# Eight PSUM banks in one pool: a bank table and a new order of turns for a four-layer transformer kernel

## The chip, the cores and the metric

One core of one Trainium2 chip runs the whole program. The metric is the device time of one execution in microseconds; the engines are TensorE (PE, with its weight loads as PEld), VectorE (DVE), ScalarE (ACT), GpSimd (POOL) and SyncE (SP, which only issues DMAs here). Everything is float32.

## The reference, cut to what matters

Eight batch elements, each 256 tokens of 128 channels, go through four layers of three blocks: self attention, cross attention to a context of 64 tokens of 96 channels, and a feed-forward block. Each block adds its result to x.

```python
h = _ln(x, w, b) * (1 + scale) + shift          # scale, shift from a condition vector
q, k, v = h @ Wq, h @ Wk, h @ Wv                # cross: k, v from the context
p = softmax(q @ k.T * hd ** -0.5)               # per head
x = x + (p @ v) @ Wo + bo
x = x + act(h @ W1 + b1) @ W2 + b2              # feed-forward
```

Layers 0 and 2 have 16 heads of 64 channels (layer 2 with rotary positions), layers 1 and 3 have 16 heads of 8 channels. Nothing crosses from one batch element to another.

## The kernel before

**Two streams.** The eight batch elements are dealt out to two streams, 0 and 1; each stream takes four elements, one after another. An element passes 12 blocks (numbered 0 to 11: self, cross and feed-forward of layers 0 to 3), so block k of a stream is block k % 12 of its element k // 12. Each stream has its own SBUF buffers and semaphores. The streams go through the same blocks, stream 1 about 10 to 20 us behind stream 0.

**Turns.** For each stream and each engine there is a generator (tensor_program, scalar_program, vector_program, gpsimd_program, sync_program). A turn is what it issues between two `yield`s: for TensorE one projection, one group of scores, one set of transposes. `in_turn` (L173) merges the two generators of an engine: the string ORDER[engine] (L75) has one digit for each turn, the stream whose turn comes next. Engines run their queues strictly in this order, so a turn that waits holds up the turns of both streams behind it. The tensor string has 1,758 digits, scalar 1,414, vector 1,966, gpsimd 296, sync 120. Within a stream the order of turns is fixed by the program.

**Banks.** PSUM has 8 banks of 128 x 512 float32. Each stream owns four, named A, B, T and O (L263). A turn that writes a bank first calls `claim` (L414) with the bank's name and with the instruction that will read the result last; claim makes TensorE wait for the reader that the bank's previous claim named. There are 2,340 claims, so 2,340 possible waits, less the first use of each bank. Which name a turn takes is written in the program: scores of a 64-channel head pair take A and B (L718), the transposed probabilities take T twice in a row (L730, `turned`), the values take O.

```python
            def claim(name, sig, *label):
                if name in reader:
                    pe.wait_ge(*reader[name])
                reader[name] = sig.at(*label)
                return b.bank[name]
```

**Self attention with 8-channel heads** (blocks 3 and 9) uses all four names in each of its large turns. `scores(x, ti)` makes four groups of scores at once, 128 x 512 each; VectorE takes row maxima of each (L1214). `maxima_turned` turns the maxima (L425), VectorE adds them to the queries (L1189, L1193), `scores_by_keys(x, kt)` makes the scores again, keys by rows, into the same four banks, and ScalarE exponentiates each (L874, out keys_probs). `values` multiplies with the values (in values_ones). Both score turns claim all four banks before their first matmul. The order within a stream is scores (0,0), (0,1), (1,0), maxima 0, by keys (0,0), scores (1,1), maxima 1, by keys (0,1), values 0, by keys (1,0), (1,1), values 1.

**Names in the profile.** All matmuls have line L422 and all transposes L425, all of ScalarE's activations L874 (helpers); groups are told apart by what they write and read. Buffers are reused: the 8-channel scores read as psum<-values,qT, the scores by keys as psum<-probsT,qT, the 64-channel scores as psum<-keys_probs,qT, and the value projection of layer 2 as psum<-weights,hT.

Of the kernel before, what the change touches and what calls it, by code (L numbers as in the profile page):

```python
# [75 lines left out]
    tensor=("0001110000000001010000111110101101111000110000110110100110101001011010010110100101100010010101010000"  # L76
            "1001111011111110010100000010001101101001111000011011101101011011001010101010101000001010101100111110"
            "1010001000110010101010100101100100100000101110100111001100101111100011101010010110010111000110101001"
            "0001110100010101101010011100111111101111101010000000011100011001111000001110110101111010110101010101"
            "1001000010101111011001010100011010110010111100000100000000011111101011110110001010010101101001011100"  # L80
            "0101101001011010010110000101011010000010011110111111100101000000100010111100011110001010111011010110"
            "1100101010101010100000101010110011111010100010001100101010101001010100110000001011001011011101001011"
            "1101001110010110110001011010101010100010101010001010111011010010101111111011111010010000000111001010"
            "0111100000111011010111101011010101010110010000101011110110010101000110101100101111000000000010000111"
            "1110101110111000110001010110100110101001011001010111000101100010011010010000100111101111111001010000"
            "0010000111110010111000101011101101011011001010101010101000001010101101101110101000100011001010111000"
            "0111000101000000101111010101100100110111010101101010010110010111001010101000001101100010110101101010"
            "0110111111101111101001000000011100011001111000001110110101111010110101010101100100001010111101010101"
            "0100011010110010111100001000001000001111110101110110001010100101101001101001010110010101101001011010"
            "0010101010000010011110111111100101000000100011001101011110001010111011010110110100101010101010000010"  # L90
            "1010110101111001010010001100101010101000111001001000001011111001010100110101110101011010001101101001"
            "1010010101100000110110001011101010110010101111111011111010010000000111000110011110000011101101011110"
            "1011010101010110010000101011110110010101000110101100101111"),
    scalar=("0010000110100100000111000111111000011100001111000011110000111100001111000010101101111001010001011010"
            "1101110100000111111100000000000010111000001011010101111111111001001010000001111101111110000000100000"
            "0001101101111100001111000011110000111100001110011110101110110011111100011001011000010001111111000011"
            "1100000000011101010011110101110101110000010111101000011111000000100010011100110111100001110000111100"
            "0011110000111100001111000011101010111000110001011010110111010000011111110000000000000111100000101101"
            "0101111111111001001010000001111101111110000000100000000111010111110000111100001111000011110000111001"
            "0111010111101011111100001100111001000001111111000011110000000010111000011111010111010111000001101110"  # L100
            "1000011111000001000010011100011111100001110000111100001111000011110000111100001111001011100100101001"
            "1010110111010000011111110000000000001011100000101101001111111111100100101000000111110111111000000010"
            "0000000111100111110001011100001111000011110000101011011101101110011111110000110101100100000111111100"
            "0011110000000100111001001111010111010111000001101110100001111100001010000010110011011110000111000011"
            "1100001111000011110000111100001100111011100011000101101011101001001001111111000000000000110110000010"
            "1101010111111111100100101000000111110111111000000010000000011101011111000101110000111100001111000011"
            "1100011011101110011111110000011101100010000111111100001111000000000111100100111101011101011100000110"
            "11101000011111"),
    vector=("0000010011110100001010110001100110010011110010101001001100101110010101100011011100101000100010011101"
            "1011000110000010111111000001000011111000000001111001110101000001111110000101111111111111110000000000"  # L110
            "0000111111110100001011110000001000101110010000000000001011001011011011001111111011111011100011010101"
            "0010111100010011110001110001111101001110000110000100001111110011111110100001100110110000011100100010"
            "1110010000000011011100010110111111111000111101011111000000001011111010000111111100000011111100000111"
            "1100000011010100011001101000110101101010110001001010111100001110010111010110000000100101110011100110"
            "0000101111110000010000111110000000101110011101010000011111100001101111111111111100000000000000111111"
            "1011000011011100000010001011100100000000000001101010111010011111011111101110110101010100110101110011"
            "0001011010110010011101010101000111100001000101111100111111110001100001101100000111000100101110010000"
            "0000111011000101101111111110001111010111110000000100111110100001111111000000111111000001111100000101"
            "0101000110011001001110101101010010100100101100111100100110100111100000001001100011111001100000101111"
            "1100001000001111100000000111100101011100000111111000011011111111111111000000000000010111111101000011"  # L120
            "0111000000010011110001000000000000101011010101101111011111101011110101010101101010001111010000111100"
            "1001100101111001100100111000000100111111011110111100001100011101000001110010001011100100000000110111"
            "0001011011111111100011110101111100000001001111101000101111110000001111111001001011000001010011001100"
            "0111000101011010101001010100110110010110101100101101011000000010011000111110011000001011111100000001"
            "0011111000000010110110101101000001111110110000111111111111110000000000000101111111001000011111000000"
            "0100101110010000000000000110110111010101101011110111111011101010010011010010111001010111000101010101"
            "1101011100011010000100011101110011111111000001100111010000011100100010111001000000001110110001011011"
            "111111100101011101111100000001001111101000101111110000001111111001"),
    gpsimd=("0101011000001111001100011000000010011111111010000101111100001011110011001010110110000011110011000110"
            "0000000101111111100100000111111000101111001101001101001010001111001100011000000000111111111010000001"  # L130
            "111110001011110011011001010010010011110011000110000000011101111111000000110111100010111100110110"),
    sync=("1000000000111111110000011111100000000010111111110000011111010100000000111111110000011111010000000001"
            "11111111000001111101"),
# [48 lines left out]
def program(nc, t, counts):  # L182

    ctx = ExitStack()
    with ctx:
# [1385 lines left out]
```

## Time and profile before

| | |
|---|---|
| median of 3 runs | 1944.09 us (1935.86 to 1944.86) |
| the profiled execution's own time | 1937.69 us |
| its span, first to last instruction | 1935.8 us |
| PE busy | 1596.0 us (82%) |
| DVE busy | 1264.0 us (65%) |
| ACT busy | 924.6 us (48%) |
| POOL busy | 314.9 us (16%) |
| mean granted TensorE clock | 0.937 of full speed |

Busy is time in which an engine executes; what is left of the span is idle. The profile puts each idle stretch of an engine down to what ended it, the releaser: "<-ACT keys_probs" means that the engine went on when ScalarE had done an instruction that writes keys_probs. If that instruction reads the bank which TensorE wants to write, the wait is for a bank; if it made the operand, the wait is for data. The clock is granted at one of two levels, 2.4 GHz (1.00) or 1.2 GHz (0.50), and a mean lies between.

### The profile page before, as it was taken

The numbers are of one execution on the slowest core, as the hardware profiler recorded it, in microseconds if no ns is written. First come the engines' busy times: TensorE is split into PE (matmuls) and PEld (weight loads), VectorE is DVE, ScalarE is ACT, GpSimd is POOL, SyncE is SP. The second block draws the span as 40 slices with busy tenths as digits, with TensorE's granted clock in tenths as the row PEclk, the third lists the DMA queues.
The fourth block names the chain that finished last, engine by engine and source line by source line (L and its number), as shares of the span: only waits on it lengthen the run. The fifth ranks groups of instructions, "written<-read, shape, count | busy, mean of one in ns | idle before, by whom it ended". The sixth has DMA issues, their size and how long they took to land.

```text
span 1935.8 us, 32429 instructions
## 1 busy us (share of the span) xinstructions
PE 1596.0 (82%) x11588; PEld 1077.5 (56%) x11588; DVE 1264.0 (65%) x3151; ACT 924.6 (48%) x2735; POOL 314.9 (16%) x454
## 2 busy tenths in 40 slices
PE   6997788777899778976899977997779987789767
PEld 5675455553667445654466734665446673556535
DVE  2867578664486748766448665876644866587754
ACT  2743446343574254632457434554245643455434
POOL 1001141310101115021010111502111010241201
PEclk9998999898998999978899989997899997999888
DMA  7000010100000002010000000201000000010000
GB/s 316 1 10 1 1 69 21 56 1 1 7 1 5 1 1 92 7 50 1 1 6 5 6 1 1 88 18 39 1 1 6 1 1 0 20 69 28 28 1 7
DMA packets 23979, 46.89 MB, mean 24 GB/s; under 512 B 4624, under 2 KB 9488, under 8 KB 23056
## 3 DMA queue, kind: packets, MB, share of 16 engines
q1 hardware_dynamic: 23824, 44.83, 6.1%
q8 instruction: 97, 1.59, 0.3%
q14 instruction: 58, 0.48, 0.1%
HBM read 16.50 MB, written 1.05 MB: 9 GB/s over the span
## 4 chain that ended last, share of the span: by engine, by line
PE 58%; DVE 18%; ACT 14%; issue 5%; POOL 2%; DMA 2%; SPq 1%; DVEq 0%; POOLq 0%; ACTq 0%
PE psum_A L422 26%; PE psum_O L422 9%; ACT keys_probs L874 9%; PE psum_B L422 8%; PE psum_T L425 7%; PE psum_T L422 5%; DVE qT L1214 4%; PE psum_A L425 2%; ACT hT L874 2%; ACT qT L874 2%; DVE keys_probs L1284 2%; DVE negmax L1263 1%; DMA weights<-in_fold 1%; POOL rstd L1375 1%; DVE x_normed L1127 1%
## 5 line engine op out<-in xcount | busy, mean ns | idle before, releaser
L1373 POOL TENSOR_SCALAR var_eps<-mean_var 128x2 f32<-128x2 f32 x96 | 20.9, 218 | 1408.4 <-DVE mean_var L1088 1408.1
L874 ACT ACTIVATE keys_probs<-psum_B,negmax 128x64 f32<-128x64 f32 (+1 forms) x512 | 196.2, 405 | 43.9 <-DVE negmax L1303 28.4
L422 PE MATMUL psum_A<-keys_probs,qT 64*64 64x64 f32 (+1 forms) x1024 | 167.8, 336 | 55.7 <-ACT keys_probs L874 29.7
L425 PE MATMUL psum_T<-consts,keys_probs 128*128 128x128 f32 x1152 | 181.7, 287 | 15.8 <-DVE keys_probs L1320 8.4
L425 PEld LDWEIGHTS psum_T<-consts,keys_probs 128*128 128x128 f32 x1152 | 128.6, 144 | 97.2 <-issue 51.9
L422 PE MATMUL psum_B<-keys_probs,qT 64*64 64x64 f32 (+1 forms) x1024 | 169.2, 337 | 0.0
L422 PEld LDWEIGHTS psum_A<-keys_probs,qT 64*64 64x64 f32 (+1 forms) x1024 | 109.4, 184 | 102.5 <-issue 37.8
L874 ACT ACTIVATE hT<-psum_T,mod 128x256 f32<-128x256 f32 x96 | 54.1, 563 | 223.1 <-PE psum_T L425 222.8
L1284 DVE TENSOR_SCALAR keys_probs<-keys_probs,rsums 128x256 f32<-128x256 f32 x512 | 153.9, 364 | 4.5
L422 PE MATMUL psum_A<-values,qT 32*128 32x512 f32 (+1 forms) x192 | 98.3, 611 | 56.1 <-DVE qT L1214 34.9
L422 PE MATMUL psum_O<-probsT,values 128*64 128x256 f32 x1024 | 137.2, 391 | 2.9 <-ACT keys_probs L874 1.8
L422 PE MATMUL psum_A<-hT,weights 128*128 128x256 f32 x384 | 117.3, 433 | 26.9 <-ACT hT L874 25.8
L1273 DVE COPY probsT<-psum_T 128x512 f32<-128x512 f32 x128 | 87.5, 686 | 72.3 <-PE psum_T L425 70.6
L874 ACT ACTIVATE keys_probs<-psum_A,negmax 128x256 f32<-128x256 f32 x256 | 119.5, 480 | 26.3 <-DVE negmax L1263 26.2
L874 ACT ACTIVATE keys_probs<-psum_A 128x512 f32<-128x512 f32 x80 | 48.6, 608 | 150.5 <-PE psum_O L422 149.8
L422 PE MATMUL psum_B<-values,qT 128*128 128x128 f32 (+2 forms) x320 | 119.4, 481 | 0.0
L422 PE MATMUL psum_O<-values,qT 128*128 128x128 f32 (+2 forms) x320 | 117.8, 476 | 0.0
L422 PE MATMUL psum_B<-hT,weights 128*128 128x256 f32 x384 | 110.6, 416 | 1.1 <-DVE qT L1160 0.9
L874 ACT ACTIVATION_READ_ACCUMULATOR keys_probs<-psum_B,negmax 128x1 f32 x512 | 111.3, 217 | 0.0
L422 PEld LDWEIGHTS psum_B<-keys_probs,qT 64*64 64x64 f32 (+1 forms) x1024 | 109.1, 184 | 0.0
L874 ACT ACTIVATE probsT<-psum_T 128x512 f32<-128x512 f32 x144 | 86.5, 603 | 45.6 <-PE psum_T L425 45.5
L874 ACT ACTIVATE qT<-psum_O 128x256 f32<-128x256 f32 x128 | 49.2, 386 | 123.4 <-PE psum_O L422 122.7
(218 smaller groups left out, 4244.4 us busy)
## 6 DMA issues: line engine op xcount, KB each, us to landing
values<-probsT SPq DMA_DIRECT2D x64, 128.0 KB, 2.0
values<-keys_probs SPq DMA_DIRECT2D x64, 128.0 KB, 2.0
keys_probs<-probsT SPq DMA_DIRECT2D x64, 128.0 KB, 2.0
weights<-in_weights SPq DMA_DIRECT2D x1, 3584.0 KB, 11.0
weights<-in_weights SPq DMA_DIRECT2D x1, 2816.0 KB, 12.9
weights<-in_fold SPq DMA_DIRECT2D x1, 2688.0 KB, 18.8
keys_probs<-keys_probs SPq DMA_DIRECT2D x16, 128.0 KB, 2.1
keys_probs<-in_mod_w SPq DMA_DIRECT2D x1, 1408.0 KB, 6.3
```

The lines of the kernel that those rows point to most:

```text
L422: return nc.tensor.matmul(out, lhsT, rhs, start=start, stop=stop)
L425: return nc.tensor.transpose(out, in_, ident[0:n, 0:n])
L874: return nc.scalar.activation(out, in_, func, **kw)
L1127: v.tensor_scalar(b.xn[:, ti, :], x_now[:, ti, :], b.mv[:, ti, 0:1], b.rstd[:, ti:ti + 1], ALU.subtract, ALU.mult).then_inc(*b.dve.mark(k, ...
L1214: v.tensor_reduce(out, b.bank["ABTO"[g]][:, :].rearrange("p (u n) -> p u n", u=2), AXX, ALU.max, negate=True).then_inc(*b.dve.mark(k, "max ...
L1263: v.tensor_reduce(b.nm[:, c:c + 2], b.bank["AB"[ti]][:, :].rearrange("p (h n) -> p h n", h=2), AXX, ALU.max, negate=True).then_inc(*b.dve. ...
L1273: v.tensor_copy(b.pT[:, 1, :], b.bank["T"][:, :]).then_inc(*b.dve.mark(k, "pT", r, 1))
L1284: last = v.tensor_scalar(pr, pr, b.rs[:, c + i:c + i + 1], None, ALU.mult)
L1373: g_.tensor_scalar(b.ve[:, :], b.mv[:, :, 1], EPS[la], None, ALU.add).then_inc(*b.pool.mark(k, "ve"))
L1375: g_.tensor_tensor(b.rstd[:, :], b.ve[:, :], minus_half[:, 0:NT], ALU.pow).then_inc(*b.pool.mark(k, "rstd"))
```

## The change

The four named banks of each stream become a list `banks` of eight. `claim` loses its name and takes the next digit of a new table, BANKS, of 2,340 digits: the bank of this claim. The dictionary `reader` is now one for both streams, so a claim can wait for a reader of the other stream. `place` notes which bank each claim got, and `bank(s, ...)` looks it up where ScalarE and VectorE read. Nothing else of the arithmetic, the tiles, the matmuls, the DMAs or the SBUF buffers changes. The five order strings are new.

```diff
-            b.bank = {n: ctx.enter_context(nc.psum_tensor(f"psum_{n}{s}", [P, 512], F32)) for n in ("A", "B", "T", "O")}
...
+        banks = [ctx.enter_context(nc.psum_tensor(f"psum{i}", [P, 512], F32)) for i in range(8)]
+        place, reader, bank_order = {}, {}, iter(BANKS)
+
+        def bank(s, *label):
+
+            return banks[place[(s,) + label]]
...
-            reader = {}
-
-            def claim(name, sig, *label):
-
-                if name in reader:
-                    pe.wait_ge(*reader[name])
-                reader[name] = sig.at(*label)
-                return b.bank[name]
+
+            def claim(sig, *label):
+
+                i = int(next(bank_order))
+                if i in reader:
+                    pe.wait_ge(*reader[i])
+                reader[i] = sig.at(*label)
+                place[(s,) + label] = i
+                return banks[i]
...
-                        for g in range(4):
-                            claim("ABTO"[g], b.dve, k, "max", x, ti, g)
-                        for g in range(4):
-                            mm(b.bank["ABTO"[g]][:, :], b.q8[quarter(g), x, ti * P:(ti + 1) * P],
+                        into = [claim(b.dve, k, "max", x, ti, g) for g in range(4)]
+                        for g in range(4):
+                            mm(into[g][:, :], b.q8[quarter(g), x, ti * P:(ti + 1) * P],
...
-                        T = claim("T", (b.act, b.dve)[h2], k, "pT", r, h2)
+                        T = claim((b.act, b.dve)[h2], k, "pT", r, h2)
...
-    tensor=("0001110000000001010000111110101101111000110000110110100110101001011010010110100101100010010101010000"
...
+    tensor=("0001110000000000001000111111001000101111110000100101011101110101010101100100100110000010111100010101"
...
+BANKS = (
+    "0123456732546624731031704132561074327014756052305213746521025416031742761403502135240762571362146043"
```

Counted from the strings:

| | before | after |
|---|---|---|
| claims (waits for a bank at most) | 2,340 | 2,340 |
| reuses of a bank whose last user was the other stream | 0 | 1,112 |
| tensor turns that take a bank claimed one or two turns earlier | 296 | 354 |
| changes of stream in the tensor string | 1,017 | 871 |
| in the vector string | 807 | 789 |
| in the scalar string | 515 | 497 |

Measured by how many turns of the other stream lie ahead of it, 990 of the 1,758 tensor turns have moved, by 1.6 turns in the mean and 10 at most; 1,087 of 1,966 vector turns (17 at most) and 666 of 1,414 scalar turns (9 at most) have too. The blocks begin at nearly the same turns as before.

Some tensor turns of block 3 of the second element of each stream (x, ti or kt in brackets), with the bank of each claim and, behind it, how many turns ago that bank was last claimed (* by the other stream):

```
turn  before                                      after
600   s1 v             O10                        s1 scores (0,0)   1:2 4:6* 7:3 0:6*
601   s1 scores (0,0)  A4 B3 T6 O1                s0 by keys (0,0)  5:5 6:2* 3:14 2:8*
602   s0 scores (1,1)  A3 B3 T3 O3                s0 scores (1,1)   1:2* 4:2* 7:2* 0:2*
603   s0 maxima 1      A1                         s1 scores (0,1)   5:2* 6:2* 3:2* 2:2*
604   s1 scores (0,1)  A3 B3 T3 O3                s0 maxima 1       4:2
605   s0 by keys (0,1) A2 B3 T3 O3                s0 by keys (0,1)  0:3 7:3 1:3 5:2*
606   s1 scores (1,0)  A2 B2 T2 O2                s1 scores (1,0)   6:3 4:2* 0:1* 3:3
607   s0 values 0      A2                         s0 values 0       7:2
608   s1 maxima 0      A2                         s0 by keys (1,0)  5:3 1:3 2:5* 4:2*
609   s0 by keys (1,0) A2 B4 T4 O4                s0 by keys (1,1)  0:3* 6:3* 3:3* 7:2
610   s1 by keys (0,0) A2 B4 T4 O4                s1 maxima 0       5:2*
611   s0 by keys (1,1) A2 B2 T2 O2                s1 by keys (0,0)  5:1 4:3* 2:3* 1:3*
612   s1 scores (1,1)  A2 B2 T2 O2                s1 scores (1,1)   0:3* 6:3* 3:3* 5:1
```

In the 64-channel self attention the two `turned` turns of one head pair, which both took T, take two different banks after the change (7 and 4 for the first pair of stream 0 in its second element).

## Rows read from the trace of the kernel before

**Rows 1.** Cores view, and the first part of the page.
```profile
core 0: 1935.8 us, clock 0.937
...
PE 1596.0 (82%) x11588; PEld 1077.5 (56%) x11588; DVE 1264.0 (65%) x3151; ACT 924.6 (48%) x2735; POOL 314.9 (16%) x454
```

**Rows 2.** The span in 40 equal slices, the granted clock in tenths.
```profile
PEclk9998999898998999978899989997899997999888
```

**Rows 3.** The chain of work that ended last, shares by engine.
```profile
PE 58%; DVE 18%; ACT 14%; issue 5%; POOL 2%; DMA 2%; SPq 1%; DVEq 0%; POOLq 0%; ACTq 0%
```

**Rows 4.** Groups of PE instructions: busy us, mean ns | idle before, releasers.
```profile
L425 PE MATMUL psum_T<-consts,keys_probs 128*128 128x128 f32 x1152 | 181.7, 287 | 15.8 <-DVE keys_probs L1320 8.4 <-ACT probsT L874 5.6 <-DVE keys_probs L1284 0.9
...
L422 PE MATMUL psum_A<-keys_probs,qT 64*64 64x64 f32 (+1 forms) x1024 | 167.8, 336 | 55.7 <-ACT keys_probs L874 29.7 <-POOL qT L1389 20.9 <-DVE qT L1160 4.4
...
L422 PE MATMUL psum_A<-values,qT 32*128 32x512 f32 (+1 forms) x192 | 98.3, 611 | 56.1 <-DVE qT L1214 34.9 <-DVE values_ones L1221 12.5 <-ACT keys_probs L874 6.5
...
L422 PE MATMUL psum_A<-probsT,qT 32*128 32x512 f32 x128 | 79.8, 716 | 28.2 <-ACT keys_probs L874 16.8 <-DVE probsT L1193 6.2 <-issue 5.2
...
L422 PE MATMUL psum_T<-weights,hT 128*128 128x512 f32 x48 | 26.6, 637 | 7.2 <-ACT values L874 7.1
...
L422 PE MATMUL psum_A<-keys_probs,hT 128*128 128x256 f32 x64 | 18.4, 411 | 5.3 <-ACT hT L874 2.6 <-ACT keys_probs L874 2.3
```

**Rows 5.** PE's waits in the whole span: us in total, times, longest us.
```profile
PE psum_A L422 <- ACT keys_probs L874: 63.9, 83, 3.7
PE psum_A L422 <- DVE qT L1214: 34.9, 22, 2.3
PE psum_A L422 <- ACT hT L874: 28.5, 48, 0.7
PE psum_T L425 <- DVE x_normed L1127: 27.1, 39, 2.7
PE psum_A L425 <- DVE qT L1214: 21.7, 17, 3.0
PE psum_A L422 <- POOL qT L1389: 20.9, 4, 6.0
```

**Rows 6.** Busy us by stretch: length, PE, PEld, DVE, ACT, POOL, clock, DMA, GB/s.
```profile
512.10:583.70 71.60, 69.77 (x462) 46.78 (x460) 52.32 (x131) 51.79 (x169) 0.00 (x0) 1.00 0.01 1
...
834.60:884.40 49.80, 37.09 (x422) 29.08 (x421) 31.66 (x69) 20.07 (x82) 13.60 (x16) 0.76 0.09 34
...
653.70:709.30 55.60, 42.32 (x328) 20.36 (x326) 30.41 (x72) 24.08 (x50) 3.14 (x6) 0.88 0.00 1
```

**Rows 7.** Timeline of PE, block 3: start us, us, instruction, idle before.
```profile
662.14 0.66 PE L422 MATMUL psum_A<-values,qT 32*128 32x512 f32 x1 [0.94 <-ACT keys_probs L874]
...
665.90 0.41 PE L425 MATMUL psum_A<-consts,qT 128*128 128x128 f32 x2 [2.62 <-DVE qT L1214]
...
667.27 1.06 PE L422 MATMUL psum_B<-values,qT 32*128 32x512 f32 x1
...
670.92 0.66 PE L422 MATMUL psum_A<-values,qT 32*128 32x512 f32 x1 [0.86 <-DVE qT L1214]
...
671.46 0.59 PE L422 MATMUL psum_B<-values,qT 32*128 32x512 f32 x1
...
678.06 0.66 PE L422 MATMUL psum_A<-probsT,qT 32*128 32x512 f32 x1 [1.16 <-ACT keys_probs L874]
...
680.02 0.77 PE L422 MATMUL psum_A<-values,qT 32*128 32x512 f32 x1 [0.82 <-ACT keys_probs L874]
```

**Rows 8.** Timeline of DVE in the same stretch.
```profile
672.05 0.69 DVE L1214 TENSOR_REDUCE qT<-psum_A 128x2 f32<-128x512 f32 x1 [1.28 <-PE psum_O L422]
...
681.67 0.69 DVE L1214 TENSOR_REDUCE qT<-psum_A 128x2 f32<-128x512 f32 x1 [6.01 <-PE psum_A L422]
```

**Rows 9.** Timeline of ACT in the same stretch.
```profile
675.85 0.60 ACT L874 ACTIVATE keys_probs<-psum_A 128x512 f32<-128x512 f32 x1 [1.23 <-PE psum_O L422]
...
681.11 0.72 ACT L874 ACTIVATE keys_probs<-psum_O 128x512 f32<-128x512 f32 x1
```

More of the change, by code:

```diff
@@ L330, in _ @@
             def _(pe):
-                ps = S[0].bank["A"]
+                ps = banks[0]
                 pe.wait_ge(mods_loaded, 32)
@@ L428, in tensor_program @@
                 yield
-                names, left, right, _ = fold_job(s, part)
+                left, right, _ = fold_job(s, part)
                 pe.wait_ge(fold_loaded, 16)
-                banks = [claim(names[u], (b.act, b.dve)[u], "fold", part, u) for u in range(2)]
+                into = [claim((b.act, b.dve)[u], "fold", part, u) for u in range(2)]
                 for c in range(4):
@@ L434, in tensor_program @@
                         rows = slice(64 * u, 64 * u + 64)
-                        last = mm(banks[u][0:CD, c * P:(c + 1) * P], left[rows, c, :], right[rows, c, :])
+                        last = mm(into[u][0:CD, c * P:(c + 1) * P], left[rows, c, :], right[rows, c, :])
                         if c == 3:
@@ L551, in project_out @@
                         if 0 in chunks:
-                            out[ti] = claim(out_banks(blk)[ti], b.dve, k, "x", ti)
+                            out[ti] = claim(b.dve, k, "x", ti)
                         for c in chunks:
@@ L568, in tensor_program @@
                     pe.wait_ge(*b.act.at(k, "hT"))
-                    A = claim("T" if cross else "A", b.dve, k, "q")
+                    A = claim(b.dve, k, "q")
                     for x in range(2):
@@ L601, in returned @@
                         yield
-                        name = "A" if cross else "T"
-                        A = claim(name, b.act, k, "attn")
+                        A = claim(b.act, k, "attn")
                         pe.wait_ge(*b.dve.at(k, "normed"))
@@ L674, in tensor_program @@
                     pe.wait_ge(*b.dve.at(k, "k"))
-                    banks = [claim("ABTO"[c], b.dve, k, "max", c) for c in range(4)]
+                    into = [claim(b.dve, k, "max", c) for c in range(4)]
                     for x in range(2):
@@ L679, in tensor_program @@
                                 rows = slice(64 * half, 64 * half + 64)
-                                last = mm(banks[2 * x + half][:, ti * N:(ti + 1) * N], b.q8[rows, x, ti * P:(ti + 1) * P],
+                                last = mm(into[2 * x + half][:, ti * N:(ti + 1) * N], b.q8[rows, x, ti * P:(ti + 1) * P],
                                           b.k8x_pair[rows, x, :, :])
@@ L692, in tensor_program @@
                     pe.wait_ge(*b.dve.at(k, "q_max"))
-                    banks = [claim("ABTO"[g], b.act, k, "exp", g) for g in range(4)]
+                    into = [claim(b.act, k, "exp", g) for g in range(4)]
                     for x in range(2):
                         for g in range(4):
-                            last = mm(banks[g][:, x * N:(x + 1) * N],
+                            last = mm(into[g][:, x * N:(x + 1) * N],
                                       b.k8x_pair[quarter(g), x, 2 * (g % 2):2 * (g % 2) + 2, :], b.q8[quarter(g), x, :])
@@ L717, in scores_by_rows @@
                             pe.wait_ge(*(b.pool.at(k, "k", p // 2) if rope else b.dve.at(k, "k", p // 2)))
-                        banks = [claim("AB"[h2], b.act, k, "exp", p, h2) for h2 in range(2)]
+                        into = [claim(b.act, k, "exp", p, h2) for h2 in range(2)]
                         for ti in range(NT):
@@ L788, in tensor_program @@
                                 pe.wait_ge(*b.dve.at(k, "k", 1))
[L789 removed]
+                        into = claim(b.dve, k, "sub", half), claim(b.act, k, "exp", half, 1)
                         if rope:
@@ L1180, in vector_program @@
                     for x in range(2):
-                        last = v.tensor_scalar(b.q8[:, x, :], b.bank["T" if kind == "cross" else "A"][:, x * N:(x + 1) * N],
+                        last = v.tensor_scalar(b.q8[:, x, :], bank(s, k, "q")[:, x * N:(x + 1) * N],
                                                vec((la, kind + "_bq"), x), float(np.float32(8.0 ** -0.5)), ALU.add, ALU.mult)
@@ L1253, in vector_program @@
                         out = b.xn[:, :, 64 * x:64 * x + 64].rearrange("p t (h d) -> p t h d", d=8)
-                        last = v.tensor_tensor(out, bank[:, 2 * x:2 * x + 2, :, 0:8],
+                        last = v.tensor_tensor(out, turned_back[:, 2 * x:2 * x + 2, :, 0:8],
                                                rs[:, 2 * x:2 * x + 2, :].unsqueeze(3).broadcast_to([P, NT, 8, 8]), ALU.mult)
```

291 lines of the change are left out of this document (155 added, 136 removed).

## The prediction

> **What bounds the kernel now.** I read the cores view and the first part of the page, the granted clock by slice, the chain, then the groups of TensorE instructions with their idle time, TensorE's waits, the busy time by stretch, and at last the timelines of one stretch of block 3.
>
> TensorE is busy for 1596.0 of 1935.8 us and the others for far less [rows 1], and the chain runs through it for 58% of the span, through VectorE and ScalarE, its readers, for 18% and 14% [rows 3]. So TensorE comes nearest to bounding the kernel, and what can be won is in the 1935.8 - 1596.0 = 339.8 us in which it is idle. The question is which part of that is for a bank.
>
> The groups answer it [rows 4]. The turns below take as operands nothing that the instruction named as releaser makes, so each was let go by the reader of a bank:
> - 8-channel scores (psum_A<-values,qT): maxima still to be taken 34.9, values_ones still to be copied 12.5, exponentials 6.5; 8-channel scores by keys (psum_A<-probsT,qT): exponentials 16.8. Together 70.7 us.
> - 64-channel scores (psum_A<-keys_probs,qT): exponentials 29.7; the transposes (psum_T<-consts,keys_probs): ScalarE's copy of T 5.6; value projection of layer 2 (psum_T<-weights,hT): its own evictions 7.1; folded cross scores (psum_A<-keys_probs,hT): 2.3. Together 44.7 us.
>
> In all 115.4 us, a third of TensorE's idle time. Beside them stand the waits for data, which a bank can't cure: hT 28.5, x_normed 27.1, the maxima that are to be turned 21.7, the rotated queries from POOL 20.9 [rows 5].
>
> By stretch it isn't spread evenly. In block 0 TensorE is busy for 69.77 of 71.60 us, at a clock of 1.00: nothing to win. In the stretch of both streams' block 3 it is busy for 42.32 of 55.60 us at 0.88, VectorE for only 30.41; in block 7 for 37.09 of 49.80 at 0.76 [rows 6]. The timeline of block 3 shows how: the score turns wait 0.94, 0.86, 1.16 and 0.82 us for readers, and the turning of the maxima 2.62 us for data [rows 7], while VectorE starves behind them, 1.28 and then 6.01 us, since its next scores stand in the queue behind turns that wait for ScalarE [rows 8].
>
> **The change part by part.** *Work.* No matmul, read or copy is added or removed, so busy times stay but for the clock. The number of waits stays as well: 2,340 claims before and after. Their semaphores change (the other stream's in 1,112 cases), which costs TensorE's queue nothing more, as each wait was issued before too. Zero, with no cover needed.
>
> *64-channel banks, 44.7 us.* The two transposes of a pair take two banks instead of T twice, and scores find a bank other than those ScalarE is still reading. The readers are not the limit here: over a stretch ScalarE is busy for 51.79 us at most, beside 69.77 of TensorE [rows 6]. What TensorE does next is ready in the other stream. The upper end is all of it, 44.7; the lower end 15, if the next wait is for the probabilities, which come from the same ScalarE and VectorE. I take 0.7 of it: 31.
>
> *8-channel banks, 70.7 us.* Here pooling gives less. A turn needs four banks, so eight banks hold two turns, exactly as two streams with four each did. The gain is only that one stream can have two score turns open at once. The table bears this out: stream 1's scores (0,1) at turn 603 take banks whose exponentials are done, and fill the 2.62 us before the maxima of stream 0 are turned. But turn 602 now takes the four banks that stream 1's scores claimed two turns earlier, so it waits for VectorE's maxima where it waited 0.94 us for ScalarE [rows 7]; and turn 606 takes one bank claimed by the turn right before it. The stalls of 1.16 and 0.82 us stand beside a run of twelve exponentials on ScalarE from 675.85 to 681.11, one starting every 0.48 us [rows 9]: no bank makes ScalarE faster; only its start, after 1.23 us of idle time, can move forward. Upper end 70.7; lower end 0. I take 0.4: 28.
>
> *The order.* It moves 990 tensor turns by 1.6 in the mean. One turn is about 1 us (1596.0 us busy over 1,758 turns gives 0.91), so the typical move is about 1.5 us of TensorE's time and the largest 10 us. It can close waits for data, such as the 21.7 us before the maxima are turned, or open new ones: in the layer-2 self attention stream 0 is let ahead, and stream 1's projections stand up to ten turns later. No DMA is added. SP's 120 turns move in 26 cases; POOL's 296 in 92. Behind a late rotated query stands all of layer 2's scoring; POOL's wait is 20.9 us in 4 cases now [rows 5]. From the rows I can bound it from above by the 21.7 us and from below by as much again lost; I take 0.
>
> *The clock.* 1 - 0.937, doubled, times 1935.8 is 244 us at 1.2 GHz [rows 1], and it falls in slices and stretches with idle time [rows 2, 6]. A group of scores takes 1.06 us there against 0.59 [rows 7]. At TensorE's 82% the low level costs 244 x 0.82 / 2 = 100 us of its time; that is the upper end. Removing 59 of 339.8 us of idle time, 17%, would in proportion take 17 us off. Half of that was hidden by waits for others: 9. The lower end is 0.
>
> Sum: 31 + 28 + 9 = 68 us. Against the profiled execution's own 1937.69 this gives 1869.7. The median of the runs, 1944.09, is 0.33% above that execution, so 1876.
>
> The time goes next to the waits for data on hT and x_normed, and to the readers: VectorE's and ScalarE's idle time shrinks.
>
> **The rivals.** *More than the forecast.* All 115.4 us come back, with some 20 of the waits before the maxima and 25 of the clock: about 160, so 1784. For it: the two streams always have other work, and VectorE is at 65% only. Against: turns 602 and 606, and ScalarE's run of exponentials. Everything above 119 us counts here: 0.12.
>
> *The wait moves from bank to data, nothing is won.* Where the reader that frees the bank is also the one that makes the next operand (maxima, then turned maxima; exponentials, then values), TensorE gets ahead by a turn and waits there instead. Then only the double use of T and of the value banks is worth something, 5.6 + 7.1, at most 25 us with a little of the clock: 1919 to 1944. For it: chained maxima and exponentials in the 8-channel blocks, and 354 turns that take a bank claimed one or two turns earlier, 296 before. Against: 29.7 us of score waits in stretches where the other stream's work is ready. The Trainium skill, "TensorE: Matmul & The Clock Gate", section "HAM oscillation — how this bites in real kernels", tells of a kernel bound by DMA waits in which PSUM double-buffering gave no further gain (125.5 us after 126.6). By that rule this change would leave about 1944; this trace speaks against it, since 115.4 us of TensorE's waits are released by readers of banks. This rival has 0.22, of which 0.07 lie within 0.5% (10 us, about what a measurement of this kernel can tell from no change), and 0.15 at 10 to 25 us of gain.
>
> *Slower by coupling.* One mechanism: a claim waits for the other stream's reader. Streams ran apart before; with 1,112 such reuses, a stream that is later than the table supposes holds the other back, in one queue. Each missed reuse costs what a bank wait costs now, 63.9 us over 83 and 34.9 over 22, about 0.8 to 1.6 us [rows 5]. It eats the forecast gain of 68 once some 60 of the 1,112 miss (5%) and gives a slower kernel by 10 us at about 70. At 100 misses of 1.2 us: 1944 - 68 + 120 = 1996. For it: the moved turns, and turn 606's immediate reuse. Against: the blocks of the two streams begin at nearly the same turns as before. 0.08.
>
> **How the numbers follow.** Forecast, gain 25 to 119 us, 0.58; more 0.12; moved to data 0.22; slower 0.08. Faster by over 0.5%: 0.58 + 0.12 + 0.15 = 0.85. Within: 0.07. Slower: 0.08. The range leaves out the last of the slower cases and the larger gains: 1825 (all 115.4 and little of the clock) to 1935 (a gain of 9).
>
> **What would show it.** TensorE's waits for readers of banks (ScalarE's exponentials, VectorE's maxima, values_ones, the copies of T) fall from 115.4 to about 55; its busy time falls only through the clock, which rises from 0.937 to about 0.945; VectorE's and ScalarE's busy time stays within 1%; block 0 stays near 70 us, the 55.60 us of block 3 shrink by 3 to 5, and the layer-2 stretches shrink most. Waits for hT and x_normed stay or grow. The prediction is wrong if bank waits fall and the span doesn't (moved to data), if many claims now wait on the other stream (coupling), or if waits on POOL's rotated queries grow past 20.9 us through the order.

## The result and the profile after

The changed kernel takes 1817.26 us (median of 4 runs, 1817.06 to 1821.29) beside 1939.97 for the kernel before in the same rounds: ratio 0.9383, 95% interval 0.9357 to 0.9410. That is 6.2% or some 120 us (the medians are 123 apart); forecast were 68, with a range that ended at 1825. The direction was right, the size was too small: the case that came is the rival "more than the forecast", which had 0.12.

The cores view and the first part of the page, after; the rows of before are [rows 1].

```profile
core 0: 1815.5 us, clock 0.954
```
```profile
PE 1541.1 (85%) x11588; PEld 1060.8 (58%) x11588; DVE 1256.6 (69%) x3151; ACT 922.4 (51%) x2735; POOL 316.7 (17%) x454
```

TensorE's idle time fell from 339.8 to 1815.5 - 1541.1 = 274.4 us, 65 less, and its busy time by 55 with the same 11,588 instructions. The clock rose from 0.937 to 0.954: 247 us at 1.2 GHz before and 167 after. The granted clock by slice, beside [rows 2]:

```profile
PEclk9999899898999989998999999998899998999789
```

The shares of the chain, beside [rows 3]: ScalarE's went from 14% to 9%, VectorE's from 18% to 21%.

```profile
PE 60%; DVE 21%; ACT 9%; issue 5%; DMA 2%; POOL 2%; SPq 0%; DVEq 0%; ACTq 0%; POOLq 0%
```

The groups of TensorE's instructions that stood in [rows 4] (all banks are called psum now, so groups that wrote different names have merged: busy us, mean ns | idle before, releasers):

```profile
L452 PE MATMUL psum<-consts,keys_probs 128*128 128x128 f32 x1280 | 186.8, 281 | 16.6 <-DVE keys_probs L1308 10.8 <-DVE keys_probs L1344 4.5 <-ACT keys_probs L898 0.8
L449 PE MATMUL psum<-keys_probs,qT 64*64 64x64 f32 (+1 forms) x2048 | 167.8, 336 | 31.6 <-POOL qT L1413 24.0 <-DVE qT L1184 2.1 <-DVE probsT L1297 2.1
...
L449 PE MATMUL psum<-values,qT 32*128 32x512 f32 (+2 forms) x1024 | 142.8, 518 | 34.3 <-DVE qT L1238 15.2 <-DVE values L1226 10.2 <-ACT keys_probs L898 4.8
...
L449 PE MATMUL psum<-probsT,qT 32*128 32x512 f32 x512 | 79.8, 705 | 17.9 <-DVE probsT L1217 11.3 <-DVE qT L1238 2.8 <-DVE qT L1213 2.0
...
L449 PE MATMUL psum<-weights,hT 128*128 128x512 f32 (+1 forms) x192 | 71.2, 495 | 0.6 <-ACT probsT L898 0.5
...
L449 PE MATMUL psum<-keys_probs,hT 128*128 128x256 f32 x128 | 30.2, 383 | 1.7 <-DVE rsums L1342 1.6
```

The reader is to see what is no longer there. Scores of 64 channels waited 29.7 us for exponentials; now POOL's queries, which are data, are nearly all that is left. Of the double use of T (5.6) and the value banks (7.1) under 1 us each is left. In the 8-channel blocks 15.2 + 4.8 + 2.8 us remain of 70.7. So some 42 us of the 64-channel part and 48 of the 8-channel part stopped being waits for banks.

TensorE's waits, beside [rows 5] (the fourth and fifth line are mostly for banks, the others for data):

```profile
PE psum L449 <- ACT hT L898: 35.1, 55, 0.7
PE psum L452 <- DVE x_normed L1151: 31.7, 41, 1.5
PE psum L449 <- POOL qT L1413: 24.0, 4, 7.5
...
PE psum L449 <- DVE qT L1238: 18.1, 27, 1.8
PE psum L449 <- ACT keys_probs L898: 13.0, 28, 1.1
...
PE psum L452 <- DVE qT L1238: 11.9, 7, 1.7
```

The waits for x_normed grew by 4.6 us and those for POOL by 3.1. Those for hT grew by 2.7 only: before, some of them stood under another bank's name, and 28.5 + 3.9 became 35.1.

```profile
PE psum_T L422 <- ACT hT L874: 3.9, 10, 0.7
```

The wait before the maxima are turned fell, from 21.7 to 11.9. The rows don't tell bank from data where one instruction is both a reader and a maker. So I paired every wait in the program's turns with the end of the instruction that it waits for, and took the later kind: before, 141.8 us for banks and 178.2 for data (some 20 us more are at start-up); after, 38.7 and 216.4. Of 103 us, 38 came back as waits for data and 65 stayed away.

The stretches that answer to [rows 6], cut at the same turns (stream 1's block 0; both streams' block 7; both streams' block 3):

```profile
487.30:548.40 61.10, 58.52 (x421) 41.13 (x420) 47.46 (x119) 46.48 (x158) 0.00 (x0) 1.00 0.01 1
787.60:832.90 45.30, 32.85 (x422) 27.70 (x422) 33.33 (x71) 19.89 (x82) 16.37 (x18) 0.85 0.11 42
612.70:666.10 53.40, 40.55 (x326) 20.49 (x326) 30.27 (x73) 24.85 (x51) 3.34 (x6) 0.88 0.00 1
```

Block 0 was called full at 69.77 busy of 71.60 us. The two stretches end at the same turn of stream 0, but stream 1 begins later now, so that the second one holds 421 instructions instead of 462 and their lengths don't compare. From the start of the block to the start of the next one a stream spends 77.4 us in the mean, against 82.3 before (309.6 and 329.0 over the four elements), so there was something to win in block 0. Block 7 went from 49.80 to 45.30 us with the clock from 0.76 to 0.85, block 3 from 55.60 to 53.40 with the clock unchanged.

The turns 602 to 606 of block 3, whose timeline before is in [rows 7]; first TensorE, then VectorE:

```profile
620.90 2.03 PE L449 MATMUL psum<-values,qT 32*128 32x512 f32 x16 [1.31 <-DVE qT L1238]
624.66 0.41 PE L452 MATMUL psum<-consts,qT 128*128 128x128 f32 x2 [1.73 <-DVE qT L1238]
...
627.44 2.09 PE L449 MATMUL psum<-values,qT 32*128 32x512 f32 x8 [1.03 <-DVE qT L1238]
```
```profile
622.03 3.68 DVE L1238 TENSOR_REDUCE qT<-psum 128x2 f32<-128x512 f32 x6 [0.75 <-PE psum L449]
...
629.51 2.48 DVE L1238 TENSOR_REDUCE qT<-psum 128x2 f32<-128x512 f32 x4 [1.63 <-PE psum L449]
635.50 0.42 DVE L1213 TENSOR_TENSOR qT<-qT,psum 128x256 f32<-128x256 f32 x1 [3.51 <-PE psum L452]
```

Stream 0's scores (1,1) at 620.90 wait 1.31 us for maxima, as the table had it: the bank of stream 1's scores, 0.94 us before for exponentials. Behind them stream 1's scores (0,1) go out in one run with them (16 instructions), VectorE has eight banks to read instead of four, and its longest idle stretch is 3.51 in place of 6.01 us [rows 8].

### The profile page after: what moved, and what is told of

The parts are those of the page before. It is cut to its first block, busy times and chain, and to the rows that moved or that the text cites. A ratio compares the mean times of both kernels' runs of the same rounds, so it can differ in the third digit from the quotient of the medians.

```text
span 1815.5 us, 32429 instructions
## 1 busy us (share of the span) xinstructions
PE 1541.1 (85%) x11588; PEld 1060.8 (58%) x11588; DVE 1256.6 (69%) x3151; ACT 922.4 (51%) x2735; POOL 316.7 (17%) x454
## 4 chain that ended last, share of the span: by engine, by line
PE 60%; DVE 21%; ACT 9%; issue 5%; DMA 2%; POOL 2%; SPq 0%; DVEq 0%; ACTq 0%; POOLq 0%
PE psum L449 51%; PE psum L452 9%; ACT keys_probs L898 5%; DVE qT L1238 5%; DVE keys_probs L1308 2%; ACT hT L898 1%; DVE negmax L1287 1%; ACT qT L898 1%; DVE x_normed L1151 1%; DMA weights<-in_fold 1%; DVE qT L1263 1%; DVE negmax L1327 1%; DVE x L1382 1%; POOL rstd L1399 1%; DVE keys_probs L1344 1%
## 5 line engine op out<-in xcount | busy, mean ns | idle before, releaser
L898 ACT ACTIVATE keys_probs<-psum,negmax 128x256 f32<-128x256 f32 (+1 forms) x768 | 312.7, 429 | 64.8 <-DVE negmax L1287 36.8
L449 PE MATMUL psum<-hT,weights 128*128 128x256 f32 x1152 | 293.2, 400 | 36.7 <-ACT hT L898 35.1
L449 PEld LDWEIGHTS psum<-hT,weights 128*128 128x128 f32 x1152 | 216.0, 197 | 89.7 <-ACT hT L898 50.2
L898 ACT ACTIVATE keys_probs<-psum 128x512 f32<-128x512 f32 x320 | 167.2, 613 | 136.5 <-PE psum L449 136.2
L452 PE MATMUL psum<-consts,keys_probs 128*128 128x128 f32 x1280 | 186.8, 281 | 16.6 <-DVE keys_probs L1308 10.8
L449 PE MATMUL psum<-keys_probs,qT 64*64 64x64 f32 (+1 forms) x2048 | 167.8, 336 | 31.6 <-POOL qT L1413 24.0
L1238 DVE TENSOR_REDUCE qT<-psum 128x2 f32<-128x512 f32 x256 | 159.9, 682 | 43.4 <-PE psum L449 43.3
L449 PE MATMUL psum<-weights,qT 128*128 128x128 f32 x1152 | 163.2, 285 | 28.7 <-ACT qT L898 22.5
L1287 DVE TENSOR_REDUCE negmax<-psum 128x2 f32<-128x512 f32 x256 | 166.1, 680 | 18.5 <-PE psum L449 18.5
L449 PE MATMUL psum<-values,qT 32*128 32x512 f32 (+2 forms) x1024 | 142.8, 518 | 34.3 <-DVE qT L1238 15.2
L898 ACT ACTIVATION_READ_ACCUMULATOR keys_probs<-psum,negmax 128x1 f32 x768 | 165.8, 216 | 0.0
```

The source lines that it names most:

```text
L449: return nc.tensor.matmul(out, lhsT, rhs, start=start, stop=stop)
L452: return nc.tensor.transpose(out, in_, ident[0:n, 0:n])
L898: return nc.scalar.activation(out, in_, func, **kw)
L1238: v.tensor_reduce(out, bank(s, k, "max", x, ti, g)[:, :].rearrange("p (u n) -> p u n", u=2), AXX, ALU.max, negate=True).then_inc(*b.dve.ma ...
L1287: v.tensor_reduce(b.nm[:, c:c + 2], bank(s, k, "exp", p, ti)[:, :].rearrange("p (h n) -> p h n", h=2), AXX, ALU.max, negate=True).then_inc ...
```

## The experiments

Each line of this table is worked out from one trace: span, TensorE busy, the rest, time at the low clock and TensorE's busy time in it, all in us (in the line of e6 and e12 the trace is e12's). The ratio is against the kernel before on the same chip.

| kernel | ratio (95%) | span | busy | idle | at 1.2 GHz | busy in it |
|---|---|---|---|---|---|---|
| before | 1 | 1935.8 | 1596.0 | 339.8 | 247 | 207 |
| e2 own four banks by table | 0.9840 (0.981 to 0.987) | 1911.9 | 1585.9 | 326.0 | 238 | 199 |
| e3 pool outside the 8-channel attention | 0.9807 (0.978 to 0.984) | 1894.0 | 1567.5 | 326.5 | 203 | 166 |
| e4 pool in 8-channel self attention | 0.9740 (0.972 to 0.976) | 1888.9 | 1565.9 | 323.0 | 184 | 153 |
| e1 pool everywhere, old order | 0.9669 (0.966 to 0.968) | 1869.5 | 1561.5 | 308.0 | 184 | 149 |
| e5 pool, new order in layers 0 and 2 | 0.9511 (0.948 to 0.955) | 1840.7 | 1547.6 | 293.0 | 180 | 144 |
| the change | 0.9383 (0.936 to 0.941) | 1815.5 | 1541.1 | 274.4 | 167 | 141 |
| e11 the change again | 0.9389 (0.936 to 0.942) | 1815.7 | 1537.9 | 277.7 | 162 | 132 |
| e6, e12 another table | 0.9336, 0.9354 (e12: 0.933 to 0.938) | 1808.6 | 1539.2 | 269.4 | 158 | 130 |
| e13 claims first | 0.9373 (0.934 to 0.940) | 1813.2 | 1540.1 | 273.1 | 159 | 134 |
| e7 fillers before four cross scores | 0.9466 (0.942 to 0.951) | 1833.7 | 1559.9 | 273.8 | 161 | 137 |
| e8 the same, and before the maxima | 0.9458 (0.942 to 0.949) | 1836.1 | 1578.9 | 257.2 | 125 | 115 |
| e10 fillers in long waits | 0.9297 (0.927 to 0.933) | 1797.5 | 1563.8 | 233.7 | 88 | 80 |
| e9 fillers in 149 turns | 0.9229 (0.920 to 0.926) | 1787.3 | 1603.5 | 183.8 | 59 | 52 |
| e14 more fillers | 0.9236 (0.920 to 0.927) | 1783.7 | 1631.8 | 151.9 | 48 | 43 |

**Banks without the order.** Four kernels keep all five old order strings and take only a bank table; in e2 a claim of stream s may take banks 4s to 4s+3 alone, in e3 only so in blocks 3, 4, 9 and 10, in e4 everywhere but in blocks 3 and 9.

```diff
+    tensor=("0001110000000001010000111110101101111000110000110110100110101001011010010110100101100010010101010000"
...
 BANKS = (
-    "0123456732546624731031704132561074327014756052305213746521025416031742761403502135240762571362146043"
+    "0123456701235647564173025647310256471305261340275613405627041320756230416237516204156374152704167304"
```

> The pool of eight banks with the old order of turns in all five strings; the table is made anew for that order: each claim takes the bank whose last reader had ended first in the trace of the kernel before. Theory 1 (the banks give most of the 120 us, the order only uses them): ratio to before 0.955 to 0.97, bank waits of TensorE from 159 to under 90 us, the time at the low clock from 247 to about 200 us. Theory 2 (the order gives most; without it the next turn in the queue waits for data a little later): ratio 0.98 to 1.00, bank waits fall but waits for data rise by nearly as much.

> Old order, each stream keeps four banks of its own, but a table picks which of the four a claim takes (the one whose reader ended first in the trace of before) in place of the fixed names. Theory 1 (what counts is sharing between the streams): ratio 0.99 to 1.00. Rival (the names were the fault, T used twice in a row while another own bank was free): 0.97 to 0.985.

> Old order; the pool of eight outside layers 1 and 3's attention, four own banks per stream inside them. The prediction had 31 us for the 64-channel part: ratio about 0.98. If nearly all of the 44.7 us of bank waits there come back and short hidden waits too: 0.97.

> Old order; the pool of eight only in the 8-channel self attention (blocks 3 and 9), four own banks per stream elsewhere. The prediction had 28 us for this part with the new order: ratio about 0.985. If eight banks hold just the same two turns as twice four did, and the order is what helps there: 0.995 to 1.00.

Measured were 0.9669, 0.9840, 0.9807 and 0.9740. The banks alone give 64 us, 0.0331 of 1936.6. That lies in the range of theory 1, but the mechanism of theory 2 is there as well: by the pairing of waits e1 has only 38.7 us of waits for banks, as many as the change, but 250.1 for data. So with the old order 72 of 103 us come back as waits for data. The 64 us are only half idle time: it fell by 32 us, and TensorE's busy time by 34, 29 of them half the fall of its busy time at the low clock (207 to 149). Nearly half of the banks' gain (e2, 31 us) needs no sharing at all, only the right one of a stream's own four: there the rival held. Sharing in the 64-channel part adds 0.3% to that, which the intervals don't separate from nothing; in the 8-channel part it adds 1.0%, and e4 as a whole came out below both figures that were expected. The groups of e1, where the reader is to compare the transposes and the hT projections with the rows of after:

```profile
L449 PE MATMUL psum<-hT,weights 128*128 128x256 f32 x1152 | 304.8, 411 | 33.0 <-ACT hT L898 32.5
L452 PE MATMUL psum<-consts,keys_probs 128*128 128x128 f32 x1280 | 196.9, 284 | 17.9 <-DVE keys_probs L1308 9.2 <-DVE keys_probs L1344 6.9 <-ACT hT L898 1.1
L449 PE MATMUL psum<-keys_probs,qT 64*64 64x64 f32 (+1 forms) x2048 | 167.4, 329 | 32.1 <-POOL qT L1413 28.2 <-ACT keys_probs L898 3.1 <-DVE negmax L1287 0.8
```
```profile
L449 PE MATMUL psum<-hT,weights 128*128 128x256 f32 x1152 | 293.2, 400 | 36.7 <-ACT hT L898 35.1 <-ACT keys_probs L898 1.6
```

The same 1,280 transposes keep TensorE busy for 196.9 us here and 186.8 in the change; the 1,152 projections for 304.8 and 293.2. With the projections that is the clock: 49 us of them ran at 1.2 GHz in e1 and 27 in the change, and half of that difference is 11 us. With the transposes it isn't: 10 and 8 us.

**The order by parts.** The orders were joined where both have had the same turns: the new one in blocks 0 to 2 and 6 to 8, the old one in the others. The table follows the same rule.

> Pool of eight everywhere; the new order in blocks 0 to 2 and 6 to 8, the old order in blocks 3 to 5 and 9 to 11 (SP's order is the new one throughout); table by the rule of the earliest ended reader. Pool with the old order gave 0.967, the full change 0.938. If the order's worth lies in the 8-channel stretches (two score turns of one stream back to back), this stays near 0.96; if it lies in the 64-channel ones (streams further apart, projections put behind transposes) it is near 0.945. The prediction put nothing on the order.

0.9511 lies half way: the order is worth 0.0158 (31 us) in the 64-channel blocks and another 0.0157 to 0.0175 in the 8-channel ones (against 0.9354 and 0.9336, the new order with the same rule of tables, the second on the same chip). Both places named in the expectation count. Where the order helps, TensorE's waits in e1 show beside those of the change: for the normed x, with which a block begins, 51.8 us here and 31.7 there, and before the maxima are turned 22.0 and 11.9.

```profile
PE psum L452 <- DVE x_normed L1151: 51.8, 56, 2.8
...
PE psum L452 <- DVE qT L1238: 22.0, 8, 3.3
```

All engines' orders were changed together; which of them does it was not measured.

**The table.** Only BANKS differs from the change.

```diff
-    "0123456732546624731031704132561074327014756052305213746521025416031742761403502135240762571362146043"
+    "0123456701234560741352607413527604137064705201352460173524652743607413541763026310627054603145327142"
```

> The full change but with another table: each claim takes the bank whose last reader had ended first in the trace of the changed kernel (only 309 of 2,340 digits are the same). If the particular table matters: apart from 0.938 by 0.005 or more, either way. If any table that avoids late readers does: 0.935 to 0.942.

> The full change with the table by earliest ended reader once more: 0.934, 0.004 under the changed kernel on the same chip, if the table is worth 8 us; equal within 0.002 if it isn't.

> The changed kernel itself on the same chip as these: 0.938, so that the other tables and fillers are compared with it in one place. If the earlier 0.934 of the other table was the chip's, this comes out at 0.934 too.

e6 gave 0.9336. On one chip the change gave 0.9389 and this table 0.9354, with intervals that overlap; twice it came out lower, by 0.0047 and 0.0035. It may be worth 7 us. The two tables share only 309 of 2,340 digits, so the gain doesn't hang on the one that was chosen.

**The clock.** Two first kernels put extra matmuls of constants into a bank just claimed, where TensorE then waits for data; e8 adds the second hunk.

```diff
+                        if half == 0 and rope:
+                            into = claim(b.dve, k, "sub", half), claim(b.act, k, "exp", half, 1)
+                            for _ in range(5 if s == 1 else 0):
+                                mm(into[0][:, :], ident, consts[:, 0:512])
...
                         A = claim(b.dve, k, "q_max", x)
+                        for _ in range(1):
+                            mm(A[:, :], ident, consts[:, 0:512])
                         pe.wait_ge(*b.dve.at(k, "max", x, 1, 3))
```

> The full change and five extra 128x512 matmuls of constants, some 4.3 us, into the bank just claimed, while TensorE waits 4.9 to 7.5 us for POOL's rotated queries ahead of stream 1's first layer-2 cross scores (4 places, 24.0 us in all). They add work and take no result away. If idle stretches cost their own length and then the low clock as well: time at 1.2 GHz in block 7 falls from 58 us by some 30, time by 8 to 15 us, ratio 0.931 to 0.935. If the low clock there costs nothing on the path: 0.938. If the filler only delays: 0.940 to 0.942.

> As the run before, and one such matmul (0.85 us) ahead of the wait for the maxima that are turned, 32 places, 19.5 us of waits there. If the clock is worth it: another 2 to 6 us faster than the run before. If these waits are already filled: slower by up to 32 x 0.85 = 27 us, ratio up to 0.95.

Measured were 0.9466 and 0.9458: e7 missed all three of its ranges, and e8 is level with it. The timeline of e7 at one of the four places says why:

```profile
809.98 6.93 PE L449 MATMUL psum<-consts 128*128 128x512 f32 x10 [5.80 <-ACT keys_probs L903]
```

The bank was not free. TensorE waited 5.80 us for exponentials of stream 0 first, and then spent 6.93 us on the filler, to 816.91, while POOL was done at 811.43. The profile had put the wait down to POOL because that ended last. In the trace of the change the bank comes free only 0.6 to 2.1 us before POOL is done at these four places; with the table of e6 (in e12) it is 9.5 to 10.1 us. What e8 adds did better: 32 more fillers, some 27 us of work, and not a microsecond slower than e7 (1831 and 1835), with the time at 1.2 GHz down from 161 to 125 us. So the last kernels, with the table of e6, choose by the trace: claims come ahead of the turn's waits for data (save a few in the cross blocks), and a table FILLS says how many 128x128 matmuls of constants a claim adds, for 0.7 of the time between the bank's release and the data. e13 has the moved claims and no filler.

```diff
                 place[(s,) + label] = i
+                for _ in range(int(next(fill_order))):
+                    nc.tensor.matmul(banks[i][:, 0:P], ident, ident, start=True, stop=True)
                 return banks[i]
...
-                        pe.wait_ge(*b.dve.at(k, "q_max", x))
                         into = [claim(b.act, k, "exp", x, kt, g) for g in range(4)]
+                        pe.wait_ge(*b.dve.at(k, "q_max", x))
```

> New order with the table of the earlier run that was 0.934; every claim that stands before a wait for data now comes ahead of it, and 149 turns whose bank is free over 0.5 us before their data get extra 128x128 matmuls of constants for 0.7 of that time (391 of them, some 82 us of TensorE's time, all inside waits for data). They write only the bank just claimed and take no result away. If idle time costs twice, by its length and by the low clock it brings: time at 1.2 GHz falls from 179 to under 110 us and the time by 15 to 35 us, ratio 0.915 to 0.926. If the low clock costs little on the path (as the prediction had it, 9 of 100 us): 0.93 to 0.935. If fillers delay real work: over 0.94.

> As the run before, but only the 38 turns whose bank is free over 1 us before their data (193 extra matmuls, some 41 us). If the clock falls mainly in long waits: nearly the same gain as with all, ratio 0.92 to 0.93. If short waits count alike: half the gain, 0.93.

> The control of the runs with fillers: claims stand ahead of the waits for data as there, no filler at all. If the fillers and the clock gave the 22 us between 0.935 and 0.923: 0.935, clock 0.955. If the moved waits gave it: 0.923 without any filler.

> Fillers for 0.95 of the free time in 181 turns, 541 matmuls, some 114 us. The clock has 59 us at 1.2 GHz left to give back, at most 24 us of TensorE's time; the fillers now reach the end of many waits. If the clock is still worth it: 0.915 to 0.920. If nearly all is won: 0.922 to 0.926; if they delay: over 0.93.

0.9229, 0.9297, 0.9373 and 0.9236. The control settles it: moved claims give nothing (0.9373, beside 0.9354 without them), fillers 0.0144, some 28 us. That is what was expected for the case in which idle time costs by its length and again by the low clock that it brings. TensorE's groups in e9, the fillers first, and its clock by slice:

```profile
L473 PE MATMUL psum<-consts 128*128 128x128 f32 x782 | 116.6, 281 | 3.4 <-DVE qT L1268 1.5 <-ACT probsT L928 1.0 <-ACT keys_probs L928 0.5
...
L480 PE MATMUL psum<-consts,x_normed 128*128 128x128 f32 x256 | 59.4, 301 | 19.5 <-DVE x_normed L1181 15.1 <-DVE x_normed L1308 3.5
L480 PE MATMUL psum<-consts,qT 128*128 128x128 f32 x256 | 44.8, 290 | 4.9 <-DVE qT L1293 1.2 <-DVE qT L1268 1.1 <-ACT qT L928 0.9
```
```profile
PEclk9999999999999999999999999999999999999989
```

782 more instructions, 116.6 us of TensorE's time, and the kernel is faster than without them. Time at 1.2 GHz fell by 100 us (159 to 59), its busy part by 134 - 52 = 82. Work takes twice as long there: in the trace of before, 128x256 instructions that follow each other without a pause start every 427 ns at the low level and every 216 ns at the high one. So the 82 are some 41 us of TensorE's time; 28, two thirds, came off the whole. The 38 longest waits alone (e10) give half. More fillers (e14) give nothing more, 0.9236, though the time at the low clock falls on to 48 us. e9, at 1788.0 us, beats both kernels.

The new order with each stream's four banks by name can't run: followed through the engines' queues, TensorE stops in the 80th turn at a bank whose reader stands in ScalarE's queue behind work that waits for a later turn of TensorE. The new order with a table of each stream's own four banks was not run, so how much of the order's gain needs the shared pool stays open.

## Why the prediction was wrong

**What bounds the kernel: right.** TensorE's bank waits were named with their places and 115.4 us. They fell to about 25 by the same rows. By the pairing of waits there were 141.8 of them: some stood under other names.

**The order, "I take 0": this step failed.** The change is 0.9383 and the pool with the old order 0.9669: 0.0286, or 55 us; with tables by one rule 0.0315, 61 us. The prediction's upper bound was 21.7, from one single wait in the rows. It left out that an order can work on all 178 us of waits for data, on top of the 72 us that the banks turn into such waits. Between e1 and the change the waits for data fell from 250.1 to 216.4 us, most of all those for x_normed (20 less) and for the maxima (10 less), and TensorE's busy time fell by 20. The evidence was at hand and was read as danger: stream 0 let ahead in layer 2's self attention, stream 1's projections ten turns later. There each of the four elements spends 82.4 us per stream with the old order and the pool, 76.6 with the new order (329.7 and 306.2 over four). What was priced at nothing is nearly half of the gain.

**The 64-channel banks, "I take 0.7 of it: 31", and the 8-channel banks, "I take 0.4: 28": over-sized, and split the wrong way.** Both terms are idle time, 59 us together. In the change it fell by 65, but the banks alone (e1) took off 32, and the other 34 came with the order. Of the waits for banks nearly three quarters went (103 of 141.8), not half; but with the old order 72 us returned as data. Sharing helps more in the 8-channel blocks, where the prediction argued that eight banks hold the same two turns (e4 below e3), and much of the 64-channel part comes from picking among a stream's own banks (e2).

**The clock, "9. The lower end is 0": mis-sized.** Busy time at the low clock fell from 207 to 141 us, and at full clock that work takes half: 33 us, 29 of them already with the banks alone. If two thirds of it reach the span, as with the fillers, that is an estimated 22 us. The prediction took low-clock time to shrink in proportion to idle time, 17%. It shrank by 32%, with 19% less idle time. Blocks 3, 7 and 9 held some 180 of the 247 us, and 3 and 9 more than half of the bank waits (86 of 142); that idle time for banks stood where the clock is low fits, but was not tested by itself. The Trainium skill, "TensorE: Matmul & The Clock Gate", section "HAM oscillation — how this bites in real kernels", reckons the penalty as the throttled time times one half. The trace agrees in the pace of the instructions, 427 and 216 ns; of the 41 us that the rule gives for the 82 us of busy time that left the low level in e9, only 28 came off the span.

**The banks' 64 us beside the forecast's 68 are luck.** The idle time was put at 59 and is 32; the clock was put at 9, and TensorE's busy time fell by 34.

**Busy time that isn't work.** The prediction had busy time fall only through the clock. 55 us less busy is 33 of clock and 22 of something else, most of it (16) with the order. Two rivals can be priced from the traces. TensorE counts 0.12 us more as busy for a piece of work when idle time follows than for the same piece when none does (both at full clock), and there are 410 such places instead of 468: an estimated 7 us. A change of stream adds under 0.02 us in these traces, and there are 146 fewer: 3 us at most. The rest stays open.

**The rivals.** "Moved to data" described what happened to 38 of 103 us, and to 72 with the old order, and no more. What the Trainium skill says of PSUM double-buffering in "TensorE: Matmul & The Clock Gate", section "HAM oscillation — how this bites in real kernels", that it gave no further gain, doesn't carry over to this kernel, with 0.9383: its case is one whose waits were for DMA, and which had already been rebuilt against them. The Trainium skill, "Perfetto Trace Analysis", section "Optimization Strategy", says that a gap repeating on the engine that should be saturated can mean too little PSUM; 0.9669 for banks alone agrees, though here the banks stayed eight and only their assignment changed. Coupling of the streams exists, 24.0 us in 52 waits for a bank that the other stream's reader frees. The prediction had 60 such waits eat its whole gain, at 1.2 us each; these cost 0.46 each, a fifth of what was won. POOL's wait grew past 20.9 us, named as a sign of a bad order: it is 24.0 with the new order, but 28.2 with the old one and the pool.

## What to carry to other kernels

Price a new order by all the waits for data it can reach, not by one of them: freed banks turn into waits for data until the queue's order uses them (64 us alone, 120 with it). Where the granted clock in the rows is below 1.00, price idle time of TensorE by its length and also by the half speed of the work beside it; here filling idle time alone gave 28 us. And before a wait is filled, see when the bank comes free: the profile names only what ended last.

## What the runs showed of the hardware that was not expected

TensorE given useless matmuls in its idle time made the kernel faster: 782 instructions more, clock 0.984 after 0.957, 1788.0 us after 1815.5. The filler of e7 began in idle time at the low level and took 6.93 us for ten 128x512 instructions, at a mean clock of 0.65; at full clock such instructions start every 0.43 us in the trace of before.
